# Two conditioned transformer layers in one launch: first loads, norm rows and filler products moved, and all engines' queues in a new order

## The diff under test

- Loads: `cond` goes first, and the `early` pack is split in three (identity; modulation weights; the rest), each with a semaphore.
- The first norm is squared, scaled and turned in three pieces (tile 0, tiles 1 to 3, tiles 4 to 7). `n_pow(1)` stands ahead of `xb(0)` and `xb(1)`.
- The products of rows in all norms (`n_xn_`, `z_xn_`, `a_xn_`, `f_xn_`) go from GpSimd to VectorE.
- `s_mod0` is three instructions rather than four, the first sum of its bias with 1.0 made ahead.
- 46 more products on a constant in 13 calls of `warm`, written into TensorE's list.
- The lists of all engines are in a new order, with other banks and other extra waits.

```diff
@@ -207,10 +208,18 @@
             def load(name, src):
                 sp.dma_start(packs[name][0][:, :], src).then_inc(in_[name], 16)
 
+
+            first, last = EARLY["ident"], columns(EARLY)[0]["shift_w"].start
+
+            def load_early(cols, name):
+                sp.dma_start(packs["early"][0][:, cols], early[:, cols]).then_inc(in_[name], 16)
+
+            sp.dma_start(cond_sb[:, :], cond).then_inc(in_["cond"], 16)
             sp.dma_start(x_in[:, 0, :], x[0:P, :]).then_inc(in_["x"], 16)
-            sp.dma_start(cond_sb[:, :], cond).then_inc(in_["cond"], 16)
+            load_early(slice(0, first), "ident")
+            load_early(slice(last, columns(EARLY)[1]), "mod_w")
+            load_early(slice(first, last), "early")
             sp.dma_start(mask_raw[:, :], mask).then_inc(in_["mask"], 16)
-            load("early", early)
             load("l0", l0)
             sp.dma_start(x_in[:, 1:TILES, :], x[P:TILES * P, :].rearrange("(t p) c -> p t c", p=P)).then_inc(in_["x_rest"], 16)
             sp.dma_start(packs["rows"][0][:, :], rows.to_broadcast([P, rows.shape[1]])).then_inc(in_["rows"], 16)
@@ -257,21 +266,19 @@
                 sp.dma_start(out[bass.ts(t, P), :], x4[t % 2][:, :]).then_inc(out_stored[t % 2], 16)
 
             z_vd(0)
+            z_vd(1)
+            z_vd(2)
             s_gst()
-            z_vd(1)
+            z_vd(3)
             s_gld()
-            z_vd(2)
-            z_vd(3)
             sp.wait_ge(z_weighed, 2)
             z_vd(4)
             sp.wait_ge(z_weighed, 3)
             z_vd(5)
-            sp.wait_ge(z_weighed, 4)
+            a_vd(0)
             z_vd(6)
-            sp.wait_ge(z_weighed, 5)
+            a_vd(1)
             z_vd(7)
-            a_vd(0)
-            a_vd(1)
             a_vd(2)
             a_vd(3)
             store(0)
...
@@ -307,10 +314,11 @@
 
             def s_turnc(b):
                 pe.wait_ge(silu_ok, 1)
-                pe.wait_ge(in_["early"], 16)
+                pe.wait_ge(in_["ident"], 16)
                 pe.transpose(bank(b)[:, 0:B], cond_silu[:, :], ident[0:B, 0:B]).then_inc(cond_turned, 1)
 
             def s_mods(b):
+                pe.wait_ge(in_["mod_w"], 16)
                 pe.wait_ge(cond_ok, 1)
                 mm(bank(b)[:, 0:B], w("early", "shift_w"), cond_t[:, :], start=True, stop=True)
                 mm(bank(b)[:, B:2 * B], w("early", "scale_w"), cond_t[:, :], start=True, stop=True).then_inc(mods_ps, 1)
@@ -331,8 +339,8 @@
 
             def n_turn(n, b):
                 begin, end = PARTS[n]
-                pe.wait_ge(in_["early"], 16)
-                made(pe, n_xn_ok, min(n, 1))
+                pe.wait_ge(in_["ident"], 16)
+                made(pe, n_xn_ok, n)
                 for t in range(begin, end):
                     last = pe.transpose(bank(b)[:, (t - begin) * P:(t - begin + 1) * P], n_xn[:, t, :], ident)
                 last.then_inc(n_turned, 1)
@@ -520,478 +528,490 @@
-            n_turn(0, 0)
-            s_count(1)
-            s_turnc(2)
-            s_mods(3)
+            s_turnc(0)
+            s_mods(1)
+            n_turn(0, 2)
+            s_count(3)
+            warm(2, 4)
             z_qkv(0, 4)
+            pe.wait_ge(cond_ok, 1)
+            pe.wait_ge(mod0_ok, 2)
             pe.wait_ge(n_xs_ok, 1)
             pe.wait_ge(keys_ok, 2)
-            pe.wait_ge(cond_ok, 1)
-            pe.wait_ge(mod0_ok, 1)
+            warm(9, 0)
             z_score(0, 0, 1)
-            z_turn(0, 5)
-            n_turn(1, 6)
+            warm(1, 5)
+            n_turn(1, 5)
+            warm(3, 6)
+            z_qkv(1, 6)
             s_ada(7)
             pe.wait_ge(z_q_ok, 1)
...
+            warm(2, 3)
+            z_up1(2, 3)
...
+            warm(5, 1)
+            z_score(6, 1, 1)
...
+            a_proj(6, 4, 5)
...
+            a_to(7, 6)
+            pe.wait_ge(a_o_ok[1], 8)
+            pe.wait_ge(a_o_ok[0], 8)
+            warm(2, 0)
+            a_proj(7, 0, 1)
+            pe.wait_ge(a_pt_ok[3], 8)
+            warm(11, 7)
+            f_tx(6, 7)
+            pe.wait_ge(a_ot_ok, 7)
+            warm(2, 2)
+            f_up3(6, 2)
             pe.wait_ge(f_y_ok, 6)
...
+            f_up1(6, 3)
             pe.wait_ge(a_ot_ok, 8)
...
+            f_tx(7, 6)
             pe.wait_ge(a_f_ok, 28)
...
+            warm(2, 4)
+            f_up1(7, 4)
+            f_up3(7, 5)
             pe.wait_ge(a_f_ok, 32)
...
+            f_down(6, 0)
+            warm(2, 1)
+            f_down(7, 1)
@@ -1026,9 +1046,15 @@
                 stt(cond_silu[:, :], cond_tanh[:, :], 1.0, cond_sb[:, :], ALU.add, ALU.mult).then_inc(silu_ok, 1)
 
             def n_ms_(part):
-                begin, end = ((0, 1), (1, TILES))[part]
+                begin, end = PARTS[part]
                 made(dve, n_ss_ok, part)
                 ts(n_ms[:, begin:end], n_ss[:, begin:end], 1.0 / C, RMS_EPS ** 2, ALU.mult, ALU.max).then_inc(n_ms_ok, 1)
+
+            def n_xn_(part):
+                begin, end = PARTS[part]
+                made(dve, n_rn_ok, part)
+                tt(n_xn[:, begin:end, :], x_in[:, begin:end, :], n_rn[:, begin:end].unsqueeze(2).to_broadcast([P, end - begin, C]),
+                   ALU.mult).then_inc(n_xn_ok, 1)
 
             def s_mask(b):
                 dve.wait_ge(counted, 1)
@@ -1050,12 +1076,16 @@
                 dve.tensor_copy(same_q16[:, :], w("early", "same_q")).then_inc(casts_ok, 1)
                 dve.tensor_copy(bias16[:, :, :].rearrange("p m k -> p (m k)"), w("early", "bias")).then_inc(casts_ok, 1)
 
+            def s_sb1():
+                dve.wait_ge(in_["mod_w"], 16)
+                ts(scale_b1[:, :], w("early", "scale_b"), 1.0, None, ALU.add).then_inc(sb1_ok, 1)
+
             def s_mod0(b):
                 dve.wait_ge(mods_ps, 1)
-                ts(mod[:, 1, :], bank(b)[:, 0:B], w("early", "shift_b"), None, ALU.add)
-                then(ts(scale0[:, :], bank(b)[:, B:2 * B], w("early", "scale_b"), 1.0, ALU.add, ALU.add))
-                then(ts(scale0[:, :], scale0[:, :], 0.1, 10.0, ALU.max, ALU.min))
-                ts(mod[:, 0, :], scale0[:, :], w("early", "norm_w"), None, ALU.mult).then_inc(mod0_ok, 1)
+                dve.wait_ge(sb1_ok, 1)
+                then(ts(scale0[:, :], bank(b)[:, B:2 * B], scale_b1[:, 0:1], 0.1, ALU.add, ALU.max))
+                ts(mod[:, 0, :], scale0[:, :], 10.0, w("early", "norm_w"), ALU.min, ALU.mult).then_inc(mod0_ok, 1)
+                ts(mod[:, 1, :], bank(b)[:, 0:B], w("early", "shift_b"), None, ALU.add).then_inc(mod0_ok, 1)
 
             def modulate(src, n_seqs, xs, h, xs_ok, count, done, which, first):
 
@@ -1068,7 +1098,7 @@
 
             def n_mod(n, b):
                 begin, end = PARTS[n]
-                dve.wait_ge(mod0_ok, 1)
+                dve.wait_ge(mod0_ok, 2)
                 made(dve, n_turned, n)
                 made(dve, n_h_ok, n - 1)
                 modulate(bank(b)[:, 0:(end - begin) * P], (end - begin) * SEQS,
@@ -1126,6 +1156,18 @@
                 made(dve, z_ss_ok, t)
                 ts(z_ms[t % 2][:, :], z_ss[t % 2][:, :], 1.0 / C, RMS_EPS ** 2, ALU.mult, ALU.max).then_inc(z_ms_ok, 1)
 
+            def z_xn_(t):
+                made(dve, z_rn_ok, t)
+                ts(z_xn[t % 2][:, :], x1[t % 2][:, :], z_rn[t % 2][:, 0:1], None, ALU.mult).then_inc(z_xn_ok, 1)
+
+            def a_xn_(t):
+                made(dve, a_rs_ok, t)
+                ts(a_xn[t % 2][:, :], x2[t % 2][:, :], a_mv[t % 2][:, 0:1], a_rs[t % 2][:, 0:1], ALU.subtract, ALU.mult).then_inc(a_xn_ok, 1)
+
+            def f_xn_(t):
+                made(dve, f_rs_ok, t)
+                ts(f_xn[t % 2][:, :], x3[t % 2][:, :], f_mv[t % 2][:, 0:1], f_rs[t % 2][:, 0:1], ALU.subtract, ALU.mult).then_inc(f_xn_ok, 1)
+
             def z_mod(t, b):
...
@@ -1241,283 +1283,320 @@
+            s_silu()
             n_ms_(0)
-            s_silu()
+            s_sb1()
+            n_xn_(0)
+            s_mod0(1)
             s_att()
             s_cast()
+            n_mod(0, 2)
             s_slot()
-            s_mask(1)
-            s_mod0(3)
-            n_mod(0, 0)
+            s_mask(3)
             n_ms_(1)
+            n_xn_(1)
+            n_ms_(2)
             z_max(0, 0, 1)
+            n_mod(1, 5)
             z_sub(0, 0, 1)
-            n_mod(1, 6)
+            n_xn_(2)
             s_mod1(7)
...
@@ gpsimd @@
             n_pow(0)
-            n_xn_(0)
+            n_pow(1)
             xb(0)
             xb(1)
-            n_pow(1)
-            n_xn_(1)
+            n_pow(2)
```

More of the change, by code:

```diff
@@ new lines, in _ @@
+            z_score(3, 1, 1)
+            pe.wait_ge(wo_ok, 1)
+            z_tx(0, 7)
+            z_to(1, 0)
+            pe.wait_ge(z_pt_ok, 2)
+            z_qkv(5, 6)
+            z_proj(1, 0)
+            pe.wait_ge(z_q_ok, 5)
+            z_turn(2, 5)
+            pe.wait_ge(z_xs_ok, 1)
+            z_up1(0, 7)
+            pe.wait_ge(z_sub_ok, 4)
+            z_up2(0, 1)
+            pe.wait_ge(z_pt_ok, 3)
```

(270 more changed lines are left out.)

1366 lines of the change are left out of this document (538 added, 828 removed).

## The computation

```python
# L0
def _adaln(x, c, ...):
    sc = silu(c)
    shift = sc @ shift_w.T + shift_b
    scale = clip(sc @ scale_w.T + scale_b + 1.0, 0.1, 10.0)
    norm = maximum(jnp.linalg.norm(x, axis=-1, keepdims=True) * x.shape[-1] ** (-0.5), EPS)
    return x / norm * norm_w * scale[:, None, :] + shift[:, None, :]
x = x + _attention(_adaln(x, c, ...), mask, qkv_w, proj_w, proj_b)   # 16 heads of 8, 32 keys
x = x + _mlp(_adaln(x, c, ...), w1, b1, w2, b2)                      # silu(x1) * x2 @ w2.T, 512 wide
# L1
ada = silu(t_emb) @ ada_w + ada_b
sh_m, sc_m, g_m, sh_f, sc_f, g_f = split(ada, 6, axis=1)
nx = _ln(x, ln1_g, ln1_b) * (1 + sc_m[:, None, :]) + sh_m[:, None, :]
o1, o2, o3, o4 = [_mha(nx, wq, wk, wv, wo, bias) for each of four]
gate = softmax(concatenate([o1, o2, o3, o4], -1) @ fus_wg + fus_bg, -1)
x = x + g_m[:, None, :] * ((gate[..., 0:1] * o1 + ... + gate[..., 3:4] * o4) @ fus_wo)
nx2 = _ln(x, ln2_g, ln2_b) * (1 + sc_f[:, None, :]) + sh_f[:, None, :]
return x + g_f[:, None, :] * (silu(nx2 @ ffn_w1) * (nx2 @ ffn_w3) @ ffn_w2)
```

## Baseline

| | |
|---|---|
| median of 3 runs | 218.13 us (217.45 to 220.14) |
| profiled execution, its own time | 216.11 us |
| span of its trace | 214.2 us, 9369 instructions |
| mean granted TensorE clock | 0.934 |
| TensorE products busy | 181.3 us (85%) |
| TensorE weight loads busy | 155.4 us (73%) |
| VectorE busy | 144.4 us (67%) |
| ScalarE busy | 118.6 us (55%) |
| GpSimd busy | 47.2 us (22%) |

### Its profile

One profiled execution on the slowest core, in us unless ns is written; L12 is line 12 of the kernel. 1 busy time (PEld: TensorE's weight loads), 2 busy tenths in 40 slices (PEclk: granted clock), 3 DMA queues, 4 the chain that ended last, 5 costly groups with the idle time before them and its releaser, 6 DMA issues.

```text
span 214.2 us, 9369 instructions
## 1 busy us (share of the span) xinstructions
PE 181.3 (85%) x4043; PEld 155.4 (73%) x4043; DVE 144.4 (67%) x432; ACT 118.6 (55%) x299; POOL 47.2 (22%) x77
## 2 busy tenths in 40 slices
PE   7438996899999996699999699999997979976383
PEld 7327875779786885588977588878986957864372
DVE  4524153575794879968469878768988839747743
ACT  7422566978396753374927538098633718861020
POOL 4290030061502003340110252200035410000400
PEclk9755699999999999999999969999999999999678
DMA  4990065001220000021100000202000020200000
GB/s 129 299 411 30 19 149 92 13 16 28 58 58 3 6 0 3 5 58 34 28 17 15 3 0 5 60 4 72 1 18 0 0 70 5 61 15 3 0 0 24
DMA packets 7656, 9.72 MB, mean 45 GB/s; under 512 B 1536, under 2 KB 5696, under 8 KB 7616
## 3 DMA queue, kind: packets, MB, share of 16 engines
q1 hardware_dynamic: 7616, 9.13, 15.1%
HBM read 5.62 MB, written 0.56 MB: 29 GB/s over the span
## 4 chain that ended last, share of the span: by engine, by line
PE 60%; DVE 22%; issue 9%; ACT 8%; POOL 1%; DVEq 0%; ACTq 0%; POOLq 0%
PE bank L409 19%; PE bank L469 7%; PE bank L414 5%; PE bank L476 4%; PE bank L485 4%; PE bank L452 3%; PE bank L463 3%; DVE a_top L1166 3%; DVE a_p L1171 3%; DVE z_g L1143 2%; PE bank L382 2%; PE bank L501 2%; DVE a_f L1207 2%; ACT z_h L1594 2%; PE bank L375 1%
## 5 line engine op out<-in xcount | busy, mean ns | idle before, releaser
L1166 DVE TENSOR_REDUCE a_top<-bank 128x16 f32<-128x512 f32 x32 | 20.8, 682 | 11.1 <-PE bank L469 11.0
L1623 ACT COPY a_pt<-bank 128x512 f32<-128x512 f32 x32 | 18.6, 597 | 10.9 <-PE bank L476 10.8
L1603 ACT ACTIVATE a_ks<-bank,slot 128x512 f32<-128x512 f32 x32 | 19.4, 696 | 7.4 <-PE bank L409 7.4
L1619 ACT ACTIVATE a_p<-a_p 128x512 f32<-128x512 f32 x32 | 20.3, 652 | 2.1 <-DVE a_p L1171 2.1
L1171 DVE TENSOR_TENSOR a_p<-bank,a_top 128x512 f32<-128x512 f32 x32 | 20.8, 672 | 0.0
L409 PE MATMUL bank<-f_h,w_ffn 128*128 128x128 f32 x128 | 19.3, 305 | 1.6 <-DVE f_h L1066 1.6
L409 PE MATMUL bank<-z_hm,w_mlp 128*128 128x128 f32 x128 | 17.9, 283 | 2.4 <-issue 1.2
L409 PEld LDWEIGHTS bank<-f_h,w_ffn 128*128 128x128 f32 x128 | 17.7, 218 | 2.4 <-issue 2.2
L476 PE MATMUL bank<-w_early,a_p 128*128 128x128 f32 x128 | 19.0, 279 | 0.0
L409 PEld LDWEIGHTS bank<-z_hm,w_mlp 128*128 128x128 f32 x128 | 15.6, 192 | 3.2 <-issue 2.0
L409 PE MATMUL bank<-a_h,w_qkv 128*128 128x128 f32 x128 | 17.2, 281 | 0.0
(11 more groups left out here) (154 smaller groups left out, 388.6 us busy)
## 6 DMA issues: line engine op xcount, KB each, us to landing
a_vs<-a_v SPq DMA_DIRECT2D x32, 72.0 KB, 2.3
gates<-gate_dram SPq DMA_DIRECT2D x4, 256.0 KB, 5.1
w_mlp<-in_mlp SPq DMA_DIRECT2D x1, 772.0 KB, 8.0
w_qkv<-in_qkv SPq DMA_DIRECT2D x1, 768.0 KB, 10.7
w_ffn<-in_ffn SPq DMA_DIRECT2D x1, 768.0 KB, 12.3
w_ada<-in_ada SPq DMA_DIRECT2D x1, 717.0 KB, 9.3
z_vs<-z_v SPq DMA_DIRECT2D x32, 18.0 KB, 2.7
out_x<-x SPq DMA_DIRECT2D x8, 64.0 KB, 1.5
```

Of the source, the lines that this page charges most:

```text
L1166: dve.tensor_reduce(a_top[t % 2][:, r, :], s, AX_X, ALU.max).then_inc(a_top_ok[r], 1)
L1603: last = act.activation(a_ks[t % 2][:, s, :, :].rearrange("p m t -> p (m t)"), bank(b), ACT.Copy, scale=slot[:, s:s + 1])
L1619: act.activation(p, p, ACT.Exp).then_inc(a_exp_ok[r], 1)
L1623: act.copy(a_pt[t % 2][:, r, :, :].rearrange("p m t -> p (m t)"), bank(b)).then_inc(a_pt_ok[r], 1)
```

## Measured

The kernel now needs 4.2% less time.

| | before | changed |
|---|---|---|
| median of the comparison's 4 runs each | 218.77 us (217.45 to 220.14) | 209.74 us (208.57 to 210.31) |
| ratio | | 0.958, 95% interval 0.950 to 0.966 |
| profiled execution: own time, span | 216.11, 214.2 us | 209.71, 207.9 us |
| TensorE products busy | 181.3 us (85%) | 185.5 us (89%) |
| VectorE busy | 144.4 us (67%) | 151.9 us (73%) |

The change made the kernel 4.2% faster, 9.0 us by the medians. The two traces differ by 6.3 us, as the profiled execution before (216.11 us) was quicker than the four timed ones of this comparison.

The account below looks back on a forecast made before the run. TensorE was taken as the limit through most of the span, except the first 30 us and last 17 us. Terms 3.7 + 0.5 + 1.5 + 1.0 + 0.5 = 7.2 us took 218.13 us to 211 us, range 205 to 217.5 us.

Parts of the forecast that it names:

- the five terms: Whole kernel: start's clock 3.7 us, earlier norms 0.5, end's clock 1.5, end's norm rows 1.0, middle's order 0.5.
- The start: Tile 1's QKV and what follows, 18 to 27 us: clock held at 1.00 by constant products, 3.7 us; earlier norms, 0.5 us.
- an earlier norm: Start, row norms of tiles 1 to 7: root ahead of x_b, three tiles, product on VectorE; adds 0.5 us.
- The end: After the last attention tile: 1.5 us from the high clock, 1.0 us from two norm rows on VectorE.
- The clock's term: End: sixteen products' records take 3.76 us at the low clock, eight take 1.13 us at the high one; 1.5 us can go.
- The rows' term: Last chain: two norm rows, each 0.80 us on GpSimd against 0.29 us for a VectorE operation; 1.0 us.
- The middle: Between start and end: a new order, with 0.5 us of the waits there counted as won.
- The added work: Whole kernel: 46 constant products, 13 us of TensorE; 24 rows at 0.29 us, 7 us of VectorE.
- The rival: Fillers overrun gaps at low clock; half their 13 us and part of VectorE's 7 us cancel the gain; no separate chance.

## Review

### Why the prediction was right, and where it was wrong

The main cause of the measured gain is the 46 products on a constant ("fillers") in TensorE's list. With them alone taken out the changed kernel takes 215.07 us, so 5.3 us of the 9.0 us hang on them (3.2 of the 4.2% by the ratios to the kernel before of each comparison). They act in two ways. Their work shortens the time that TensorE spends at its lower clock: at the end sixteen records of FFN products take 2.02 us with them and 3.76 us without. And they move the places at which TensorE stops for its next instructions. With seven of them taken out at 83 us it takes 213.81 us, although the trace is 2.0 us ahead at 110 us; the stops are 9.1 us instead of 5.0 us. With 12 of the middle taken out it takes 214.28 us and stops for 11.4 us. With the same 12 as products of 32x32x32 in the same places, it takes 208.47 us.

Of the 5.4 us between the traces without and with all 46, 1.9 us come behind the last attention output product, where the sixteen records alone account for 1.7 us, and 2.2 us are longer stops. The other 1.3 us are left by difference; they would be what the clock gives ahead of the end, less what the fillers cost there.

- Time and direction: 211 us was forecast, within 205 to 217.5 us; 209.74 us was measured. Three of the five terms did not come true as they were reasoned, and what took their place was as large, so that the total came this near is in part luck.
- The start, forecast at 3.7 us for a clock held at 1.00 from 18 to 27 us and 0.5 us for an earlier norm: 4.1 us were won at the first attention tile, so the size is right, and the step that gives it failed. The clock was not held there. It is at 0.50 from 18.0 to 24.8 us in the changed kernel (8.3 to 25.4 us before), behind 2.33 us in which TensorE stood idle. What the traces show in its place is that this work starts 4.0 us earlier (17.62 us instead of 21.62 us) and that the low time ahead of it is shorter (3.4 us up to 18 us, where it was 9.7 us). Without the fillers it starts at 18.33 us and the first attention tile comes 2.7 us later, so 2.7 of the 4.1 us hang on them. With the loads and the norm's pieces put back as before, this work starts at 18.77 us but runs at 1.00, and the first attention tile comes at 43.85 us against 44.05 us; the kernel takes 209.02 us (ratio 0.964 against 0.958), which is no difference that the runs can show. The idle time that stands ahead of the fall of the clock holds a new collision: a small VectorE operation of the norm took 2.04 us beside GpSimd's `x_b`, 1.25 us of them on the chain that ended last.
- The end, forecast at 1.5 us for the clock and 1.0 us for two rows on VectorE: 2.1 us were won. The clock's term held: sixteen FFN records went from 3.76 to 2.02 us, and without the fillers this stretch takes 15.9 us instead of 14.0 us, 1.9 us. The rows' term was too large: each row went from 0.80 to 0.34 us, but with all 24 later rows back on GpSimd the same stretch takes 14.3 us, 0.3 us more. That kernel took 1.0 us more as a whole, lost ahead of the end, and its stops are 1.9 us longer.
- The middle, forecast at 0.5 us from the new order: this step failed too. The traces differ by 0.1 us there, but this is a balance of larger things. The new order without the fillers, the rows on VectorE and the new start takes 217.31 us, ratio 1.001, so by itself it gives nothing. The forecast priced the fillers as 13 us of TensorE's time and as clock, and put at nothing what 184 more instructions (92 products and 92 weight loads) do to the places at which the stops fall. Seven of the fillers are worth 4.1 us, nearly all of it by that, and 12 are worth 4.5 us.
- The added work, 13 us on TensorE and 7 us on VectorE: it was added (VectorE 144.4 to 151.9 us), and 3.2 us of the fillers landed on the chain that ended last, 2.5 us of them five fillers at 83 us and at the low clock. TensorE's busy time rose by only 4.2 us, as less of its work ran at the low level. The rival, fillers that overrun their gaps so that half of the 13 us lands on the chain and 219 us come out, did not happen at that size: the nine ahead of the first scores took 2.92 us.
- Fillers alone are no recipe: 45 of them in the idle places of the kernel before gave 0.6% (216.30 us).
- 2.7 us of the 9.0 us by the medians are not in the pair of traces (6.3 us). The profiled execution before took 216.11 us, where its four timed ones took 217.45 to 220.14 us; no cause is claimed for that part. Nor is one for what is left of the gain without the fillers, 1.0% with an interval of 0.2 to 1.8%.

Why TensorE stops where it does is shown: at the ends of its blocks of 256 instructions, as the last section counts. Why one block comes late and another in time is not shown.

### What to carry to other kernels

Before crediting a filler product to the clock, put a tiny product in its place: same instructions, no work. If the time stays, the gain did not come from its work, and it can go with the next edit. Look at the clock in that trace too, as tiny products moved it here (3.4 us at the low level at the end against 6.8 us without any). Read the clock over the very work that a forecast wants it for. Read the idle time of TensorE that has no releaser as a term of its own, above all in runs of small products, and compare it between two traces before looking for causes near the edit. And undo each part of a change of many parts: here the part with the clearest story, the norm brought forward, gave nothing that could be measured.

### What the runs showed of the hardware

**TensorE stops at the ends of its blocks of 256 instructions.** The page's part 3 for the changed kernel:

```profile
q1 hardware_dynamic: 7904, 9.13, 16.2%
q8 instruction: 33, 0.54, 1.1%
q14 instruction: 9, 0.07, 0.1%
```

Its 33 packets on q8 are 16,384 bytes each and take 0.9 to 1.4 us. TensorE has 8,513 records (4,135 products, as many weight loads, 243 of its sequencer), which is 33 times 256 and 65 more. The traces of the eleven kernels have 73 stops of TensorE of 0.5 us or more with no releaser. For each, this is the time in us from the end of the last q8 packet to the end of the stop, and how many records of TensorE had started before it ended:

```
7 fillers out:  stop of 1.62 us ends 116.56  lag 1.31  record 4802 = 18 x 256 + 194
                stop of 2.02 us ends 151.57  lag 1.42  record 6337 = 24 x 256 + 193
                stop of 1.77 us ends 188.63  lag 1.49  record 7873 = 30 x 256 + 193
changed kernel: stop of 1.12 us ends 106.12  lag 1.27  record 4289 = 16 x 256 + 193
                stop of 0.60 us ends 119.82  lag 1.24  record 5057 = 19 x 256 + 193
46 fillers out: stop of 1.17 us ends 120.83  lag 1.39  record 4801 = 18 x 256 + 193
72 of 73 stops: lag 1.20 to 1.64, and 193 or 194 records past a multiple of 256
```

(The one exception, 1.86 us in the kernel before at 122.65 us, fits neither.) The packets end at least 3.4 us apart, so this is no chance: TensorE waits there for its next block. The five kernels with the same list of TensorE instructions (the changed one, and those with the rows back on GpSimd, with the loads and the norm's pieces put back, and with 12 or all 46 fillers tiny) stop for 5.0 to 7.0 us in all. With 28 instructions fewer it is 9.1 us and with 48 fewer 11.4 us, as the ends of the blocks then lie at other products.

The Trainium skill, "Runtime: NRT & Kernel Launch", section "Instruction fetch mechanics", says that the instruction memory is refilled in blocks of 16 KiB (256 instructions) through a queue that the sequencer drives itself. The trace agrees in size and count. It says too that the cost is mostly hidden; here it isn't: the stops sum to 5.0 us in the changed kernel and 9.1 us with 7 fillers out. What makes a packet come late was not tried.

**A small VectorE operation stood still beside a GpSimd one.** The timeline of the kernel with the 46 fillers out:

```profile
13.79 2.80 POOL L1920 TENSOR_TENSOR x_b<-x_in,w_rows 128x128 f32<-128x128 f32 x2
...
14.59 2.04 DVE L1038 TENSOR_SCALAR n_ms<-n_ss 128x4 f32<-128x4 f32 x1
```

It ends at 16.63 us and `x_b` at 16.59 us; in the changed kernel at 15.92 and 15.89 us, in the one with the loads and the norm's pieces put back (128x7 elements) at 13.46 and 13.43 us. In the changed kernel the same operation on 128x3 elements, ahead of `x_b`, took 0.17 us. The Trainium skill, "SBUF — State Buffer", section "SBUF: two separate sides", calls the port pair of VectorE and GpSimd an exclusive lock, held for a whole instruction; that fits these three ends, though which kinds of VectorE operations it strikes was not tried.

**PEclk can be missing.** For the kernel with the 46 fillers out, a window by engine, and a line of the timeline in it:

```profile
20.00:25.00 5.00, 5.00 (x95) 4.63 (x86) 1.25 (x7) 2.64 (x10) 0.00 (x0) 1.00 0.06 15
```

```profile
23.11 0.64 PE L361 MATMUL bank<-n_h,w_l 128*128 128x128 f32 x2
```

The same two records in the kernel with the loads and the norm's pieces put back, in a stretch with a recorded clock of 1.00:

```profile
21.41 0.39 PE L353 MATMUL bank<-n_h,w_l 128*128 128x128 f32 x2
```

The window says 1.00, the product's 0.64 us says the lower level. The first record of the clock in that trace is at 27.3 us, and everything ahead of it is shown as 1.00. So a clock's row at the start of a trace, and the mean of a run, are checked against the duration of a known product.
